# Deformable convolution over eight images: the loop's products, weights and masks at other steps, and the last final product split

## The diff under test

Of the three blocks left over for the next image, the second and third run at its steps 2 and 3 instead of 1 and 2, and the third value product follows at step 4 instead of 3. The y weights are chosen at steps 2, 6 and 8 instead of 1, 3 and 7, and most masks are spread at other steps. The row windows of images 1 and 2 (eight groups) are spread over images 1 to 3, three, three and two; VectorE copies those in bank 4 out in the same step. After the last step the last image's blocks follow in the order of before, the first of the three being issued inside step 8. Its `final` waits for two value products, issues its three upper products, and then waits for the third.

```diff
-MASKS = [{4: (0, 0), 5: (0, 1), 6: (0, 2), 8: (0, 3)}, {0: (0, 4), 2: (0, 5), 6: (1, 0), 8: (1, 1)},
-         {0: (1, 2), 2: (1, 3), 6: (1, 4), 8: (1, 5)}, {0: (2, 0), 2: (2, 1), 6: (2, 2), 8: (2, 3)},
-         {0: (2, 4), 2: (2, 5)}, {0: (3, 0), 2: (3, 1), 6: (3, 2), 8: (3, 3)}, {0: (3, 4), 2: (3, 5)}, {}]
+MASKS = [{4: (0, 0), 5: (0, 1), 7: (0, 2)}, {0: (0, 3), 1: (0, 4), 3: (0, 5), 5: (1, 0), 7: (1, 1)},
+         {0: (1, 2), 3: (1, 3), 5: (1, 4), 7: (1, 5)}, {0: (2, 0), 3: (2, 1), 5: (2, 2), 7: (2, 3)},
+         {0: (2, 4), 3: (2, 5)}, {0: (3, 0), 3: (3, 1), 5: (3, 2), 7: (3, 3)}, {0: (3, 4), 3: (3, 5)}, {}]
...
-    (1, 2): (9, 6), (1, 3): (10, 6), (1, 4): (11, 4), (1, 5): (12, 4),
-    (2, 2): (13, 6), (2, 3): (14, 6), (2, 4): (15, 4), (2, 5): (16, 4)}
+    (1, 2): (9, 6), (1, 3): (10, 6), (1, 5): (11, 4), (2, 2): (12, 6), (2, 3): (13, 6), (2, 5): (14, 4),
+    (3, 2): (15, 6), (3, 3): (16, 6)}
...
-SEL_Y = {1: 0, 3: 1, 7: 2}
+SEL_Y = {2: 0, 6: 1, 8: 2}
 BLOCKS = {6: (0, 0), 7: (0, 1), 8: (1, 0)}
-LATE = {0: (1, 1), 1: (2, 0), 2: (2, 1)}
+LATE = {0: (1, 1), 2: (2, 0), 3: (2, 1)}
...
-                    if m == 3 and i:
+                    if m == 4 and i:
                         values(i - 1, 2, it)
...
-                        if (i, m - 1) in PAIRS_AT:
-                            g, src = PAIRS_AT[i, m - 1]
-                            if g % 2:
+
+                        for at in (m - 1, m):
+                            g, src = PAIRS_AT.get((i, at), (0, 0))
+                            if g % 2 and (at == m) == (i > 0 and src == 4):
                                 window_out(g, it, src)
...
-                reach(pe, s_vals, VALS * (i + 1), it)
+                reach(pe, s_vals, VALS * (i + 1) - (i == B - 1), it)
...
                 upper(0, 2, False)
+                if i == B - 1:
+                    reach(pe, s_vals, VALS * B, it)
                 below(1, 0, 0)
...
-                            windows_out(8 + 4 * i, it)
+                            windows_out(8 + 3 * i, it)
...
                         block_of_products(i, *BLOCKS[m], it)
+                        if (i, m) == (B - 1, 8):
+                            block_of_products(i, *LATE[0], it)
...
-                        if i == 0 or m in (3, 5):
+                        if i == 0 or m == 3:
                             windows_out(g - 1, it)
...
-                        if i in (1, 2) and isinstance(it, int):
-                            windows_out(6 + 4 * i, it)
+                        if i in (1, 2, 3) and isinstance(it, int):
+                            windows_out(7 + 3 * i, it)
...
-                for m in range(3):
+                for m in (2, 3):
                     block_of_products(B - 1, *LATE[m], it)
                 final(B - 1, it)
```

## What the kernel has to compute

```python
x = x + _L0_conv_ref(_gn(x), ...)              # local attention
# _L1_conv_ref(_gn(x), w_om, b_om, w_dcn):
om = conv3x3(x, w_om) + b_om
o1, o2, mask = jnp.split(om, 3, axis=1)
offset, mask = jnp.concatenate([o1, o2], axis=1), sigmoid(mask)
# for each of 9 taps, 4 groups: bilinear sample of x at (py, px), times the mask
py = hh - PAD + ki + dy;  px = ww - PAD + kj + dx
v = g(y0,x0)*(1-wy)*(1-wx) + g(y0,x0+1)*(1-wy)*wx + g(y0+1,x0)*wy*(1-wx) + g(y0+1,x0+1)*wy*wx
v = v * mask
x = x + relu(jnp.einsum('ogck,bgckhw->bohw', wr, v))
```

## Baseline

| What | Value |
|---|---|
| median of 3 runs | 207.06 us (206.66 to 207.31) |
| the profiled execution's own time | 207.24 us |
| its span | 205.1 us |
| granted TensorE clock, mean | 0.998 |
| TensorE busy (matmul) | 180.4 us, 88% |
| VectorE busy | 161.3 us, 79% |
| ScalarE busy | 106.3 us, 52% |
| GpSimd busy | 86.2 us, 42% |
| chain that ended last | PE 66%, DVE 16%, ACT 6%, issue 4% |

### Its profile

One profiled execution on the slowest core, in us unless ns is written; L12 is line 12 of the kernel. 1 busy time (PEld: TensorE's weight loads), 2 busy tenths in 40 slices (PEclk: granted clock), 3 DMA queues, 4 the chain that ended last, 5 costly groups with the idle time before them and its releaser, 6 DMA issues.

```text
span 205.1 us, 4582 instructions
## 1 busy us (share of the span) xinstructions
PE 180.4 (88%) x1806; PEld 127.2 (62%) x1806; DVE 161.3 (79%) x268; ACT 106.3 (52%) x199; POOL 86.2 (42%) x103
## 2 busy tenths in 40 slices
PE   0398997979899989999889999999969999998980
PEld 0234944644356544477578779639958789877870
DVE  0899778994768859887889779717999798899922
ACT  1146057500007784688748757836766687864000
POOL 8237952864013096504444344240661554442000
PEclk9999999999999999999999999999999999999999
DMA  6940000000130000010011000000002000000000
GB/s 189 327 33 2 3 0 0 3 0 0 29 77 19 20 27 9 25 36 3 9 36 25 0 3 0 3 0 3 9 25 70 20 2 16 0 16 2 19 0 21
DMA packets 8499, 5.54 MB, mean 27 GB/s; under 512 B 4887, under 2 KB 7461, under 8 KB 8473
## 3 DMA queue, kind: packets, MB, share of 16 engines
q1 hardware_dynamic: 8089, 4.25, 8.1%
q10 hardware_dynamic: 288, 0.89, 1.4%
q0 software_dynamic: 96, 0.06, 0.1%
HBM read 2.82 MB, written 0.52 MB: 16 GB/s over the span
## 4 chain that ended last, share of the span: by engine, by line
PE 66%; DVE 16%; ACT 6%; issue 4%; DMA 3%; POOL 2%; SPq 0%; DVEq 0%; ACTq 0%; POOLq 0%
PE ps L1254 20%; PE ps L1228 10%; PE ps L1148 10%; PE ps L1044 4%; PE ps L1165 3%; DVE smp_prod L777 3%; DMA x_parts<-in_x 3%; PE ps L1296 3%; PE ps L1302 3%; PE ps L1081 3%; PE ps L1213 2%; PE ps L1199 2%; DVE smp_prod L888 2%; PE ps L1182 2%; DVE windows_attention L873 1%
## 5 line engine op out<-in xcount | busy, mean ns | idle before, releaser
L888 DVE TENSOR_TENSOR smp_prod<-ps,hx_selx 128x768 f32<-128x768 f32 x72 | 67.5, 953 | 10.1 <-PE ps L1228 8.8
L1254 PE MATMUL ps<-smp_prod,windows_attention 128*64 128x192 f32 (+2 forms) x512 | 54.9, 336 | 0.0
L1254 PEld LDWEIGHTS ps<-smp_prod,windows_attention 128*64 128x64 f32 x512 | 40.1, 136 | 4.1 <-ACT windows_attention L575 0.3
L1228 PE MATMUL ps<-haty,by_rows 128*64 128x256 f16 x432 | 39.4, 275 | 2.0 <-DVE smp_prod L888 1.8
L451 POOL TENSOR_SCALAR disty<-disty 64x512 f32<-64x512 f32 (+1 forms) x23 | 13.5, 586 | 64.3 <-ACT haty L596 64.2
L1228 PEld LDWEIGHTS ps<-haty,by_rows 128*64 128x64 f16 x432 | 26.1, 109 | 9.7 <-DVE smp_prod L888 3.9
L604 ACT ACTIVATE hx_selx<-ps 128x512 f32<-128x512 f32 x36 | 21.3, 591 | 10.8 <-PE ps L1213 10.8
L458 POOL TENSOR_TENSOR haty<-disty,haty 64x512 f16<-64x512 f32 (+1 forms) x23 | 24.0, 1042 | 1.9
L1148 PE MATMUL ps<-conv_staged 128*108 128x512 f32 (+1 forms) x60 | 23.3, 521 | 0.7 <-ACT x_parts L568 0.7
L606 ACT ACTIVATE hx_selx<-hx_selx 128x512 f32<-128x512 f32 x36 | 22.7, 631 | 1.2
L591 ACT ACTIVATE disty<-ps 128x512 f32<-128x512 f32 (+1 forms) x24 | 12.5, 521 | 12.3 <-PE ps L1199 12.3
(11 more groups left out here) (140 smaller groups left out, 273.2 us busy)
## 6 DMA issues: line engine op xcount, KB each, us to landing
x_parts<-in_x SPq DMA_DIRECT2D x2, 256.0 KB, 5.2
bcast<-in_bcast SPq DMA_DIRECT2D x2, 256.0 KB, 6.6
x2seq<-x_parts SPq DMA_DIRECT2D x2, 256.0 KB, 3.7
out<-x_parts SPq DMA_DIRECT2D x8, 64.0 KB, 2.2
vals_attw<-in_cf ACTq DMA_DIRECT2D x1, 480.0 KB, 5.8
stack_m<-x_parts SPq DMA_DIRECT2D x12, 36.0 KB
kept<-in_cf ACTq DMA_DIRECT2D x1, 390.5 KB, 4.2
conv_staged<-in_wom SPq DMA_DIRECT2D x1, 324.0 KB, 6.8
```

The source lines that it names most:

```text
L888: nc.vector.tensor_tensor(pairs, rows, cols.unsqueeze(1).to_broadcast([P, QUARTERS, HW]), ALU.mult).then_inc(s_mult, 1)
L1228: ins = nc.tensor.matmul(ps[h * C:(h + 1) * C, at:at + HW], by_matrix(a, QUARTERS - 1 - k)[:, h * C:(h + 1) * C], haty[i % 2][:, p * HW:(p ...
L1254: return nc.tensor.matmul(dst[:, at:at + strips * 3 * SP].rearrange("p (s k n) -> p s k n", k=3, n=SP), rows, sampled(i, ki, m, first, str ...
```

## On the chip

New time over old: 0.9838, so faster.

| What | Before | After |
|---|---|---|
| median | 207.19 us of 4 runs (206.66 to 207.38) | 203.97 us of 4 runs (203.47 to 204.06) |
| span of the profiled execution | 205.1 us | 202.1 us |
| TensorE busy | 180.4 us | 180.4 us |

The ratio is 0.9838, with a 95% interval of 0.9817 to 0.9859: 3.2 us faster, twice the forecast 1.6 us, at a time inside the range. TensorE is as busy as before, so the 3.0 us of the span are idle time of TensorE: 205.1 - 180.4 = 24.7 us before, 202.1 - 180.4 = 21.7 us after.

The account below looks back on a forecast made before the run. From 85 us on the loop was taken as bounded by TensorE. Tail 0.6, windows 0.7 and loop's end 0.3 us summed to 1.6 us, so 205.4 us, with a range of 203.7 to 207.3 us.

Parts of the forecast that it names:

- Moving work between steps can only win back idle time of TensorE.: In the loop from 85 us on: TensorE is the bound, no step removes its work, so only its idle time can go.
- The tail: Last image's final product: upper rows start with the third value product and hide its 0.57 us plus two handovers, about 0.6 us.
- The windows of image 1: Four window transposes wait for bank copies, TensorE idling 0.92 us in three; three windows, products ahead and same-step copy regain 0.7 us.
- The idle time in image 4: Near 151 us: 0.89 us of TensorE idle time stays, since VectorE is busy 3.00 of 3.00 us there.
- The loop's end: Near the end: 0.79 us idle in ten from light steps 3 and 4; spreading the blocks gives back about 0.3 us.
- The way to the other side: Second y weights, chosen at step 6, arrive late for the next image's step 1: 0.4 us in seven images, about 209.3 us.
- a queue of 2.3 us: Ahead of the second y weights' estimated 3.6 us chain, against roughly 5.5 us of TensorE's steps; would cost 0.4 us per image.

Follow-up runs that it names:

- the split alone: The kernel before with only the last final product split, its three upper products ahead of the wait for the third value product: 207.05 us, ratio 0.9971.

## Afterwards

### Why the forecast had the direction right and half the size

The change took 3.2 us (207.19 to 203.97 us, ratio 0.9838, 0.9817 to 0.9859), where 1.6 us were forecast (from 207.06 us that is 205.46 us; the forecast wrote 205.4). The main cause is where the steps without a block of products lie: in the changed loop they are apart from each other, and almost none of them uses bank 7. Bank 7 takes the y selections and masks in turn, and ScalarE has to copy each out before the next. Before, the blocks left over from one image ran at steps 0, 1 and 2 of the next, so steps 3 and 4 were the short ones, side by side, and step 3 chose y weights: in image 6 it took 1.38 us, 0.37 us of it waiting for ScalarE's copy of a mask. Now steps 1 and 4 are short, 0.38 and 0.57 us in image 6, and selections and masks stand in others. Both halves of this, the blocks' steps and those of bank 7, are needed. With only the first y selection put back from step 2 to step 1, the kernel took 206.51 us, 2.5 us more than the changed one, with TensorE standing 0.80 us at step 1 of image 6 until ScalarE had copied the mask. With only the late blocks put back at steps 1 and 2 it took 206.75 us, 2.8 us more: steps 1 to 5 of images 5 to 7 took 2.39 us more for the same instructions, 0.66 us of it in the last image, which uses no bank 7 and waits for VectorE alone. These runs show what either half costs when it is put back; a kernel with both put back and nothing else was not run.

Point by point:

- "Moving work between steps can only win back idle time of TensorE." Right: TensorE's busy time is 180.4 us in both kernels, and the 3.0 us of the span are idle time. With parts of the change put back it rose, by 1.1 us for weights and masks, since some waiting counts as busy there (below).
- The tail, 0.6 us for running the last upper products ahead of the third value product. The mechanism was right, the size was not: from the end of the blocks to the copy of the result it was 1.85 us instead of 2.24 us, both in the changed kernel and with the split alone, so 0.39 us (by median that kernel took 207.05 us beside 207.56 us, which the interval, 0.9928 to 1.0015, doesn't tell from nothing). The upper products' time was taken as if the lower ones came after it; the lower ones started 0.49 us after the first upper one, and only that could be hidden.
- The windows of image 1, 0.7 us. About right in size: with the windows of images 1 to 3 put back the kernel took 204.44 us, 0.5 us more, which the runs don't tell from no difference; the spans say 0.6 us, and so do images 1 to 3 by themselves (49.94 us instead of 49.30 us). Waits for the copies fell from 1.8 to 0.2 us, but to 0.8 us with the windows put back, so more than half of that fall came from the blocks that now run ahead of them. What the sum lacks is the rest of these images: from 50.88 us before to 49.94 us with the windows put back, 0.94 us came from the other moves, and image 1 alone was 1.28 us shorter in the changed kernel.
- The idle time in image 4, where VectorE is full, stays. Right in the main: TensorE idled 1.56 us from 140 to 160 us before and 1.38 us after, and image 4 took 14.25 us instead of 13.95 us.
- The loop's end, "spreading the blocks gives back about 0.3 us". This is the step that failed. Images 5, 6 and 7 gave 0.30, 0.95 and 0.55 us, 1.80 us in sum. The forecast priced one stretch by its idle time and gave the moved selections and masks nothing but a risk. It saw the light steps 3 and 4 as a cost near the end only, and never asked which light step had to wait for bank 7, though two such waits (0.7 us in sum) stood in the view of waits before.
- The way to the other side: the second of the next image's three y selections, now at step 6 instead of 3, could bring its weights too late for step 1 of that image. It came close. From the end of their last operation on GpSimd to the first `spread_y` that reads them there were 3.4 to 9.3 us before, and 0.15 to 1.5 us in the changed kernel. In image 7, with the 0.15 us, step 0 took 1.38 us; with weights and masks put back it took 1.14 us, so about 0.24 us was lost, once, and not 0.4 us in seven images. In image 5 the selection ended at 166.7 us, its chain at 170.7 us and the product that reads it began at 171.2 us: 4.0 us of chain where 3.6 us were estimated, and 4.5 us of steps instead of 5.5; in the kernel before, steps 7, 8 and 0 already took 4.7 us there. The forecast needed a queue of 2.3 us ahead of the chain to lose time this way. There was none, but with 0.5 us to spare there would have been no room for it.

The waits of the profile also under-priced what was put back: with weights and masks at their old steps (206.66 us) TensorE's listed waits in the loop rose by 1.2 us and the time by 2.7 us. Part of a wait hides in rows that count as busy (below). What each light step would cost if neither bank 7 nor VectorE held it up was not measured.

### What to carry to other kernels

In a loop of uneven steps on one engine, write beside each step how long it is and which shared buffer it takes; a buffer's next use belongs in a step long enough for the other engine to empty it, behind whatever that engine does first in its own order. Light steps should stand apart, between heavy ones. Such moves work together: here putting back either of two cost 2.5 to 2.8 us of the 3.2, so the parts of a new order are not priced one by one. And a wait ahead of a product is worth only what runs before its first dependent instruction, not the whole group's time.

### What the runs showed of the hardware

A wait costs TensorE more than its idle time. Six products of `spread_y` take 0.33 us on the chain when TensorE comes from other work, and 0.52 us when it comes from a wait. In the kernel before, first after a wait of 0.64 us, then without one:

```profile
189.62 0.52 PE ps L1228 x6
...
191.49 0.33 PE ps L1228 x6
```

They are not issued more slowly: by the timeline the next work starts 0.35 us after the first of the six in the one case (189.62 to 189.97) and 0.33 us in the other (191.27 to 191.60). One such product takes 0.27 us from its start to its end (which the profile models), and while work follows on, that time overlaps with the next products'. At a wait it stands alone and still counts as busy, so by these rows about 0.19 us a wait is missed. That a wait shorter than this isn't seen at all is a conclusion from it, not a measurement.

The granted clock fell to half at 104.2 us, 2.0 us after the end of a wait of 2.77 us (99.4 to 102.2 us), while TensorE worked again, and was back by 108 us. This was in the kernel with the late blocks and the third value product both put back. A wait of 1.2 us had no such fall in the profiled execution of the kernel before; in the kernel with both put back the second fall, at 155.4 us, came after one of 1.19 us (from 153.6 us), with TensorE busy 0.59, 0.63 and 0.18 us of the three microseconds from 152 us. So the length of the longest wait alone doesn't tell these cases apart. The Trainium skill, "TensorE: Matmul & The Clock Gate", Part 1 (The HAM clock gate), says that this gate has two states only, 1.2 and 2.4 GHz, set by how busy the array has been. The trace agrees, with 0.50 and 1.00 as its levels and 0.58 to 0.71 only where a microsecond holds both, and here a part of the price was paid after the wait had ended. What the falls cost there wasn't separated from the wait.
